# Splitting the first slice of a chunk's second half into high and low parts, with its batch's last slice turned in PSUM

## What was changed

The first slice of a step's second batch is no longer multiplied as fp32, but split like the others. Exceptions (`two_full`) are the last stage (the 32 steps of the LAST visits) and the steps of the first three row blocks (of 1024 rows) whose y isn't known yet (42 steps); the other 126 steps are changed. In a changed second batch GpSimd makes the low parts of slices 0 to 2 (before: 1 to 3), so it still has three; slice 3 is turned into the PSUM buffer and its low part is VectorE's, as in every first batch. The subtraction for that buffer stands on VectorE between the next batch's two turns. Split operands are kept for seven of a chunk's eight slices in place of six; the fp32 operand of the second batch's first slice is kept as well, where `two_full` needs it. The scratch for GpSimd's transfers is set to 4096.

```diff
-SPLITS = BATCH - 1
+SPLITS = SLICES - 1
+BY_POOL = (BATCH - 2, BATCH - 1)
+FULL2_PAIRS = 3
+FULL2_Y = 4
...
-    def by_vector(n):
-        return n % 2 == 0
+    def two_full(n):
+        v, c, _, known = batches[n]
+        kind, i, _ = visits[v]
+        return kind == LAST if kind != FIRST else i < FULL2_PAIRS and not known
+
+    def has_full(n):
+        return n % PER_CHUNK == 0 or two_full(n)
+
+    def in_psum(n):
+        return n % PER_CHUNK == 0 or not two_full(n)
+
+    psums = [sum(in_psum(m) for m in range(n)) for n in range(TOTAL + 1)]
+
+    def slices(n):
+        first = 1 if has_full(n) else 0
+        return first, first + BY_POOL[n % PER_CHUNK]
...
-        high = sb("high", [P, HIGHS, SPLITS, ROWS], F32R)
-        x_full = sb("x_full", [P, CHUNKS * FULLS, F])
+        high = [sb(f"high{k}", [P, BY_POOL[k] + 1, ROWS], F32R) for k in range(HIGHS)]
+        x_full = sb("x_full", [P, CHUNKS, F])
...
             def turn(n):
...
-                m = SPLITS if by_vector(n) else BATCH
+                m = BATCH - 1 if in_psum(n) else BATCH
                 view = adj_in[:, q % RING, :, :].rearrange("p g (s c) -> p s g c", c=QUAD)
                 nc.vector.transpose(turned[t][:, 0:m, :].rearrange("p s (g r) -> p s g r", r=QUAD),
                                     view[:, k * BATCH:k * BATCH + m, :, :]).then_inc(turned_ready, 1)
-                if by_vector(n):
+                if n > 0 and in_psum(n - 1):
+                    low_of_psum(n - 1)
+                if in_psum(n):
                     if n > 0:
-                        dve.wait_ge(low_ps_ready, n // 2)
+                        dve.wait_ge(low_ps_ready, psums[n])
                     nc.vector.transpose(turned_ps[:, :].rearrange("p (g r) -> p g r", r=QUAD),
                                         view[:, k * BATCH + m, :, :]).then_inc(turned_ps_ready, 1)
-                else:
-                    low_of_psum(n - 1)
...
             def heighten(n):
...
-                    if by_vector(n):
-                        act.wait_ge(low_ps_ready, n // 2)
+                    if in_psum(n - HIGHS):
+                        act.wait_ge(low_ps_ready, psums[n - HIGHS + 1])
                 act.wait_ge(turned_ready, n + 1)
-                nc.scalar.copy(high[:, n % HIGHS, parts, :],
-                               turned[t][:, 1:1 + parts.stop, :]).then_inc(high_ready, 1)
-                if by_vector(n):
-                    act.wait_ge(turned_ps_ready, n // 2 + 1)
-                    nc.scalar.copy(high[:, n % HIGHS, SPLITS - 1, :], turned_ps[:, :]).then_inc(high_ps_ready, 1)
+                nc.scalar.copy(high[n % HIGHS][:, 0:s1 - s0, :], turned[t][:, s0:s1, :]).then_inc(high_ready, 1)
+                if in_psum(n):
+                    act.wait_ge(turned_ps_ready, psums[n + 1])
+                    nc.scalar.copy(high[n % HIGHS][:, s1 - s0, :], turned_ps[:, :]).then_inc(high_ps_ready, 1)
...
             def highs(n):
...
-                for to, (full, split), begins_here, _ in here:
-                    nc.tensor.matmul(to, full[:, k, :], turned[t][:, 0, :], start=begins_here, stop=False)
+                if has_full(n):
+                    for to, (fulls, split), begins_here, _ in here:
+                        nc.tensor.matmul(to, fulls[k], turned[t][:, 0, :], start=begins_here, stop=False)
...
-                for s in range(SPLITS):
-                    if s == SPLITS - 1 and by_vector(n):
-                        pe.wait_ge(high_ps_ready, n // 2 + 1)
-                    for to, (full, split), _, _ in here:
+                s0 = slices(n)[0]
+                for s in range(s0, BATCH):
+                    if s == BATCH - 1 and in_psum(n):
+                        pe.wait_ge(high_ps_ready, psums[n + 1])
+                    for to, (fulls, split), _, _ in here:
                         for u in (1, 0):
-                            last = nc.tensor.matmul(to, split[:, k * SPLITS + s, u, :], high[:, n % HIGHS, s, :],
+                            last = nc.tensor.matmul(to, split[:, k * BATCH + s - 1, u, :], high[n % HIGHS][:, s - s0, :],
                                                     start=False, stop=False)
...
-    nc = _bacc.Bacc("TRN2", target_bir_lowering=False, num_devices=1)
+    nc = _bacc.Bacc("TRN2", target_bir_lowering=False, num_devices=1, dynamic_dma_scratch_size=4096)
```

More of the change, by code:

```diff
@@ L124, in bass_adj_resnorm @@
     BLOCKS = N // ROWS
-    FULLS = PER_CHUNK
     LOAD = 16 * QUADS
@@ L212, in bass_adj_resnorm @@
         YC = CHUNKS - 1
-        y_bytes = YC * PER_CHUNK * SPLITS * 2 * F * 4
+        y_bytes = YC * SPLITS * 2 * F * 4
         slot_bytes = BATCH * ROWS * 4
         at = (nc.sbuf_base + 31) // 32 * 32
-        x_bytes = CHUNKS * PER_CHUNK * SPLITS * 2 * F * 4
+        x_bytes = CHUNKS * SPLITS * 2 * F * 4
         x_at = at + y_bytes + SLOTS * slot_bytes
         sb("slab", [P, (y_bytes + SLOTS * slot_bytes + x_bytes) // 4])
-        y_split = nc.alloc_sbuf_tensor_at("y_split", [P, YC * PER_CHUNK * SPLITS, 2, F], F32R, offset=at)
+        y_split = nc.alloc_sbuf_tensor_at("y_split", [P, YC * SPLITS, 2, F], F32R, offset=at)
         x_raw = nc.alloc_sbuf_tensor_at("x_raw", [P, CHUNKS, SLICES, F], F32, offset=at)
+        raw_bytes = CHUNKS * SLICES * F * 4
+        assert FULL2_PAIRS * SPLITS * 2 * F * 4 <= raw_bytes
+        x_full2 = nc.alloc_sbuf_tensor_at("x_full2", [P, CHUNKS, F], F32, offset=at + raw_bytes)
         turned = [nc.alloc_sbuf_tensor_at(f"turned{t}", [P, BATCH, ROWS], F32, offset=at + y_bytes + t * slot_bytes)
@@ L226, in bass_adj_resnorm @@
         adj_in = sb("adj_in", [P, RING, GROUPS, CCOLS])
-        high = sb("high", [P, HIGHS, SPLITS, ROWS], F32R)
-        x_full = sb("x_full", [P, CHUNKS * FULLS, F])
-        x_split = nc.alloc_sbuf_tensor_at("x_split", [P, CHUNKS * PER_CHUNK * SPLITS, 2, F], F32R, offset=x_at)
+        high = [sb(f"high{k}", [P, BY_POOL[k] + 1, ROWS], F32R) for k in range(HIGHS)]
+        x_full = sb("x_full", [P, CHUNKS, F])
+        x_split = nc.alloc_sbuf_tensor_at("x_split", [P, CHUNKS * SPLITS, 2, F], F32R, offset=x_at)
+        y_last2 = nc.alloc_sbuf_tensor_at("y_last2", [P, F], F32, offset=x_at + (BATCH - 1) * 2 * F * 4)
         tiles_at = x_at + x_bytes // CHUNKS
@@ L235, in bass_adj_resnorm @@
         normed1 = nc.alloc_sbuf_tensor_at("normed1", [P, TILES, F], F32, offset=tiles_at + (PARTS + 1) * ROWS * 4)
-        y_full = sb("y_full", [P, YC * FULLS, F])
+        y_full = sb("y_full", [P, YC, F])
+        y_full2 = sb("y_full2", [P, YC - FULL2_Y, F])
         x_sum = sb("x_sum", [P, 2, SLICES])
@@ L285, in y_of @@
             if c < YC:
-                return (y_full[:, c * FULLS:(c + 1) * FULLS, :],
-                        y_split[:, c * PER_CHUNK * SPLITS:(c + 1) * PER_CHUNK * SPLITS, :, :])
-            return x_of(0)
+                return ((y_full[:, c, :], y_full2[:, c - FULL2_Y, :] if c >= FULL2_Y else None),
+                        y_split[:, c * SPLITS:(c + 1) * SPLITS, :, :])
+            split = x_split[:, 0:SPLITS, :, :]
+            return (x_full[:, 0, :], y_last2[:, :]), split
         def x_of(c):
-            return (x_full[:, c * FULLS:(c + 1) * FULLS, :],
-                    x_split[:, c * PER_CHUNK * SPLITS:(c + 1) * PER_CHUNK * SPLITS, :, :])
+            return (x_full[:, c, :], x_full2[:, c, :]), x_split[:, c * SPLITS:(c + 1) * SPLITS, :, :]
         adj_loaded = [sem(f"adj_loaded{s}") for s in range(RING)]
@@ L404, in _ @@
                         sp.wait_ge(turned_ready, n + 1)
+                        if in_psum(n):
+                            sp.wait_ge(turned_ps_ready, psums[n + 1])
                         load_adj(sp, (0, 1), q)
@@ L423, in low_of_psum @@
                 t = n % SLOTS
-                dve.wait_ge(high_ps_ready, n // 2 + 1)
-                nc.vector.tensor_tensor(low[t][:, SPLITS, :], turned_ps[:, :],
-                                        high[:, n % HIGHS, SPLITS - 1, :].bitcast(F32),
+                dve.wait_ge(high_ps_ready, psums[n + 1])
+                nc.vector.tensor_tensor(low[t][:, BATCH - 1, :], turned_ps[:, :],
+                                        high[n % HIGHS][:, BY_POOL[n % PER_CHUNK], :].bitcast(F32),
                                         ALU.subtract).then_inc(low_ps_ready, 1)
@@ L506, in low_of_y @@
                     s, d = 2 * t + half, e * TILES + t
-                    if s % BATCH:
-                        o = s // BATCH * SPLITS + s % BATCH - 1
+                    if s > 0 and (i, s) != (YC, BATCH):
                         last = nc.vector.scalar_tensor_tensor(
-                            y_of(i)[1][:, o, 1, :], nat[:, t, :], dinv_all[:, d:d + 1],
-                            y_of(i)[1][:, o, 0, :].bitcast(F32), ALU.mult, ALU.subtract)
+                            y_of(i)[1][:, s - 1, 1, :], nat[:, t, :], dinv_all[:, d:d + 1],
+                            y_of(i)[1][:, s - 1, 0, :].bitcast(F32), ALU.mult, ALU.subtract)
                 last.then_inc(y_low, 1)
```

(33 more changed lines are left out.)

## What the kernel has to compute

```python
def reference(x, adj, h, W, b):
    x = layernorm(x + 0.9 * (adj @ x) + 0.1 * h)
    fc = x @ W + b
    d = adj.sum(axis=1)
    s = 1 / (sqrt(d) + 1e-8)
    return layernorm(x + (adj * s[:, None] * s[None, :]) @ fc)
```

## The kernel as it stood

| | before |
|---|---|
| median of 3 runs | 1628.44 us (1627.45 to 1629.12) |
| the profiled execution's own time | 1630.27 us |
| its span | 1628.5 us |
| PE busy | 1571.0 us (96%), 5984 instructions |
| DVE busy | 1178.9 us (72%) |
| ACT busy | 755.9 us (46%) |
| POOL busy | 1303.4 us (80%) |
| granted TensorE clock | 0.995 |
| HBM | 276 GB/s over the span; 308 between 100 and 300 us, 243 between 700 and 900 us |

### Profiler output for the unedited kernel

One profiled execution on the slowest core, in us unless ns is written; L12 is line 12 of the kernel. 1 busy time (PEld: TensorE's weight loads), 2 busy tenths in 40 slices (PEclk: granted clock), 3 DMA queues, 4 the chain that ended last, 5 costly groups with the idle time before them and its releaser, 6 DMA issues.

```text
span 1628.5 us, 17360 instructions
## 1 busy us (share of the span) xinstructions
PE 1571.0 (96%) x5984; PEld 1097.7 (67%) x5984; DVE 1178.9 (72%) x1353; ACT 755.9 (46%) x1171; POOL 1303.4 (80%) x640
## 2 busy tenths in 40 slices
PE   4899899999999999999999999999999999999997
PEld 2566577777777777777777777767777777666564
DVE  4878988787676666656586768676665776888886
ACT  4665554454444443433353435344433443456566
POOL 5999999798776777657587779687776787799997
PEclk9999999999999999999999999999999999999999
DMA  9999999999999999999999999999999999999995
GB/s 287 332 326 311 292 321 305 287 304 274 264 266 264 247 239 253 219 236 217 236 255 273 302 252 307 257 305 255 262 274 261 259 274 268 296 324 339 334 318 162
DMA packets 446263, 450.10 MB, mean 276 GB/s; under 512 B 17248, under 2 KB 440416, under 8 KB 446176
## 3 DMA queue, kind: packets, MB, share of 16 engines
q1 hardware_dynamic: 220352, 213.54, 51.8%
q10 hardware_dynamic: 216608, 211.84, 51.0%
q0 software_dynamic: 9216, 23.61, 4.8%
HBM read 438.44 MB, written 10.49 MB: 276 GB/s over the span
## 4 chain that ended last, share of the span: by engine, by line
PE 75%; POOL 9%; DMA 8%; DVE 4%; ACT 2%; issue 1%; ACTq 1%
PE acc L903 35%; PE acc L894 22%; PE acc L915 17%; POOL low L742 6%; DMA x_raw<-in_x_dram 4%; DMA adj_in<-in_adj_dram 3%; DVE turned L439 2%; POOL out_dram L794 1%; ACT x_raw L571 1%; PE nat L950 1%; ACTq L366 1%; ACT high L591 1%; DVE x_sum L418 1%; PE nat L924 0%; PE side L942 0%
## 5 line engine op out<-in xcount | busy, mean ns | idle before, releaser
L742 POOL TENSOR_TENSOR low<-turned,high 128x1024 fp32r<-128x1024 f32 (+1 forms) x400 | 1172.2, 2950 | 293.9 <-ACT high L591 292.0
L439 DVE STREAM_TRANSPOSE turned<-adj_in 128x1536 f32<-128x1536 f32 (+1 forms) x400 | 814.5, 2036 | 354.2 <-PE acc L915 296.8
L591 ACT CAST high<-turned 128x1024 fp32r<-128x1024 f32 (+1 forms) x400 | 506.0, 1265 | 820.4 <-PE acc L903 504.4
L903 PE MATMUL acc<-high,x_split 128*128 128x512 f32 x1728 | 597.8, 460 | 15.9 <-ACT high L591 15.9
L903 PEld LDWEIGHTS acc<-high,x_split 128*128 128x128 f32 x1728 | 326.4, 190 | 213.5 <-issue 115.8
L903 PE MATMUL acc<-high,y_split 128*128 128x512 f32 x1344 | 426.6, 426 | 0.0
L903 PEld LDWEIGHTS acc<-high,y_split 128*128 128x128 f32 x1344 | 251.9, 188 | 103.8 <-issue 44.4
L894 PE MATMUL acc<-turned,x_full 128*128 128x512 f32 x576 | 298.2, 599 | 17.2 <-DVE turned L439 17.2
L915 PE MATMUL acc<-low,x_split 128*128 128x512 f32 x864 | 283.0, 394 | 8.1 <-POOL low L742 8.0
L915 PE MATMUL acc<-low,y_split 128*128 128x512 f32 x672 | 227.0, 392 | 3.4 <-POOL low L742 3.4
L894 PE MATMUL acc<-turned,y_full 128*128 128x512 f32 x448 | 228.6, 592 | 0.0
(11 more groups left out here) (71 smaller groups left out, 474.1 us busy)
## 6 DMA issues: line engine op xcount, KB each, us to landing
adj_in<-in_adj_dram SPq DMA_DIRECT2D x398, 512.0 KB, 9.3
adj_in<-in_adj_dram ACTq DMA_DIRECT2D x398, 512.0 KB, 11.7
part_scratch<-normed POOLq DMA_DIRECT2D x19, 256.0 KB, 7.1
resid<-in_x_dram POOLq DMA_DIRECT2D x64, 64.0 KB, 6.7
h_in<-in_L_gnn_h_dram POOLq DMA_DIRECT2D x64, 64.0 KB, 6.6
part_in<-part_scratch POOLq DMA_DIRECT2D x16, 256.0 KB, 6.7
out_dram<-normed POOLq DMA_DIRECT2D x40, 64.0 KB, 5.8
x_raw<-in_x_dram SPq DMA_DIRECT2D x16, 128.0 KB, 11.1
```

Of the source, the lines that this page charges most:

```text
L439: nc.vector.transpose(turned[t][:, 0:m, :].rearrange("p s (g r) -> p s g r", r=QUAD), view[:, k * BATCH:k * BATCH + m, :, :]).then_inc(tur ...
L591: nc.scalar.copy(high[:, n % HIGHS, parts, :], turned[t][:, 1:1 + parts.stop, :]).then_inc(high_ready, 1)
L742: nc.gpsimd.tensor_tensor(low[t][:, 1:1 + parts.stop, :], turned[t][:, 1:1 + parts.stop, :], high[:, n % HIGHS, parts, :].bitcast(F32), AL ...
L903: last = nc.tensor.matmul(to, split[:, k * SPLITS + s, u, :], high[:, n % HIGHS, s, :], start=False, stop=False)
```

## A guess before measuring

The prediction took TensorE's matmuls to bound the middle and the adjacency load both ends. From 1628 us it took 31 saved and added 6 given back: 1603 us, range 1595 to 1619.

## Measured

New time over old: 0.9769, so faster.

| | before | after |
|---|---|---|
| median | 1628.61 us (4 runs, 1627.45 to 1629.12) | 1590.70 us (4 runs, 1589.59 to 1595.39) |
| ratio | | 0.9769, 95% interval 0.9750 to 0.9789 |
| the profiled execution's own time, its span | 1630.27, 1628.5 us | 1589.90, 1588.1 us |
| PE busy | 1571.0 us, 5984 matmuls | 1535.6 us, 6166 matmuls |
| DVE busy | 1178.9 us (72%) | 1278.5 us (81%) |

The kernel is 37.9 us faster (34 to 41 by the interval).

The account below looks back on a forecast made before the run.

Parts of the forecast that it names:

- The mechanism of the forecast: Mid-kernel, where TensorE is busy 200 of 200 us: three fp32r matmuls (0.684 us) replace one fp32 matmul (0.855 us), 182 times.
- The saving for each replacement: On TensorE in the 126 changed batches: 0.17 us saved per replaced fp32 matmul, 31 us for 182.
- What is given back: Added turns, subtractions and copies, some 100 us of VectorE and 73 of ScalarE, were to cost 6 us.
- the waits that the forecast expected: In runs of single-target batches, TensorE (2.7 us a batch) waits a little for VectorE (3.1 us), GpSimd or the load.
- the four buffers: Buffering that was to even out most of the waits in runs of single-target batches; no separate size given.
- The ways to slower: PSUM chain or smaller scratch: 0.4 us in each of 126 batches costs 50 us, giving 1647 us; chance of slower 0.08.
- The chain of turn, subtraction, turn and copy through the one PSUM buffer: Now in every batch, it might delay the last slice; 0.4 us in each of 126 batches would cost 50 us.
- The smaller scratch: Scratch for GpSimd's own transfers might stall GpSimd; 0.4 us in each of 126 batches would cost 50 us.

## Review

### Why the change gained more than was forecast

The mechanism of the forecast held: TensorE bounds the kernel between its load-bound ends, three fp32r matmuls are cheaper than one fp32 matmul, and so the time falls by the difference for every matmul replaced. This is the main cause of the measured 37.9 us, and it was shown from both sides. With the old TensorE stream put back in the changed kernel, the new work of VectorE and ScalarE kept, the time was 1628.16 us, 1.0003 of the kernel before. With only TensorE's stream changed and the other engines' work as it had been, it was 1589.67, against 1590.70 with the whole change. The step that failed was the size of two terms, and both erred to the same side.

- **The saving for each replacement: forecast 0.17 us, measured 0.206.** The forecast took 0.228 us for an fp32r matmul from six of them in a row, and 5.81 us for a two-target batch from one period; what was left for each of the two fp32 matmuls was 0.855. The next period in the very rows it quoted was 5.85 us, the median of the 50 such batches in the middle stretch is 5.847, and matmuls far from an fp32 one start every 0.227 us. By these numbers the fp32 matmul costs (5.847 - 18 x 0.227) / 2 = 0.88 us with two targets and 2.947 - 9 x 0.227 = 0.90 with one, and the replacement saves 0.20 and 0.22. The forecast used the price from two targets for the single targets too. The error of 0.035 is small against either price, but a sixth of their difference: some 6 us over 182 replacements. Part of the cost doesn't even lie in the fp32 record: the next eight or nine fp32r matmuls start 0.231 to 0.232 us apart on average in place of 0.227, and this goes away with the fp32 matmul. Nor was the short period chance noise. The batch that the forecast took, at 703.11 us, stands right behind eight small matmuls for a finished row block:

```profile
702.22 1.06 PE L950 MATMUL nat<-w_sb,acc_sb 128*128 128x128 f32 x8
```

The six batches that stand behind such matmuls take 5.809 to 5.815 us, the other 44 take 5.846 to 5.847.

- **What is given back: forecast 6 us, measured 1 to 2.** The forecast saw that VectorE would need 3.1 us for each batch, and TensorE only 2.7 with one target, and expected waits. Between the opening of the fourth row block and the last stage the added work cost 1.7 us (980.9 against 979.2 without it), and the whole kernel 1.0. Batch by batch, all of the 1.7 us lies in two places, at 817 to 847 and 961 to 981 us. Both begin in the same way: VectorE works on a layer norm first and turns a slice late, and the copy and the matmul follow late.

```profile
816.02 0.85 DVE L493 BATCH_NORM_STATS2 bn<-nat 128x6 f32<-128x128 f32 x4
816.91 0.39 DVE L497 BATCH_NORM_AGGREGATE side<-bn 128x2 f32<-128x6 f32 x4
817.21 1.75 DVE L468 STREAM_TRANSPOSE turned<-adj_in 128x1536 f32<-128x1536 f32 x1
819.07 1.48 ACT L618 CAST high<-turned 128x1536 fp32r<-128x1536 f32 x1 [1.47 <-DVE turned L468]
820.69 2.08 PE L931 MATMUL acc<-high,x_split 128*128 128x512 f32 x8 [0.37 <-ACT high L618]
```

So the waits that the forecast expected do exist, but in two places alone. That the four buffers even the rest out was named in the forecast, and given too small a weight. That VectorE gets ahead while a two-target batch holds TensorE for 5 us and more is a likely reason; no run here tried it.

- **The ways to slower.** The chain of turn, subtraction, turn and copy through the one PSUM buffer did not delay the last slice: no wait for that copy stands among TensorE's waits in the middle stretch, and in its changed batches the last slice's first matmul starts 0.226 to 0.231 us behind the one before it, with the chain as without it. The smaller scratch alone, in the kernel before, gave 1629.21 us, 1.0007 (0.9997 to 1.0016): no stall, and no gain.
- **The sum with the measured terms.** 35.1 us for the 170 replacements of the middle stretch, 2.4 for the other 12 at 0.20, less 1.7: 35.8 of the 37.9. The 2 us that are left lie inside the interval (34 to 41). They may belong to the last stage, which took 231.7 and 232.1 us in two traces with the new stream and 233.5, 235.2 and 236.3 in three with the old one; whether the stage really gains, and how, was not tried.

TensorE's price by rows, 0.88 to 0.90 us for an fp32 matmul against 0.227 for an fp32r one, is a ratio of 3.9 to 4.0. The Trainium skill says in "FP8 and Floating Point Precision", section "TensorE Precision Notes", that true FP32 takes four passes through the array; the traces agree in the ratio, though they show two records of 0.428 us for each fp32 matmul and not four. An estimate by that page, three passes in place of four, is a saving of a quarter of the fp32 price, 0.22 us, which is what a batch with one target gave.

GpSimd's subtractions took 3510 and 2403 ns after the change and 3503 and 2397 before, with 126 more subtractions on VectorE that read one operand from PSUM. The Trainium skill says in "SBUF — State Buffer", section "SBUF: two separate sides", that VectorE and GpSimd exclude each other on a shared pair of ports, VectorE when it runs in a two-port mode, or with two SBUF inputs while GpSimd reads SBUF. These lengths agree with it, since the new subtraction has only one SBUF input; no run here gave VectorE a slice's subtraction with two, so the other side of the rule isn't shown.

### What to carry to other kernels

Where TensorE's records leave no gap over a long stretch, cost a change of its stream by the median period of whole batches of each kind, old against new, and not by a difference of two prices taken from one period: the difference is small, and one period that was 0.04 us short in 5.85, as it stood right behind other small matmuls, took several us off the forecast. Work added to another engine was nearly free there, with that engine's busy share well below TensorE's: some 100 us more of VectorE (68% to 81% of the middle stretch) cost 1.7 us, in the two places where VectorE had a layer norm to do as well. Look in the trace for the place where the wait would arise before pricing it.

### What the runs showed of the hardware that was not expected

An fp32 matmul slows the fp32r matmuls behind it. In a single-target batch of the kernel before, the matmuls from the second high one on start 0.233, 0.236, 0.224, 0.231, 0.236, 0.228 and 0.232 us apart, by the median over the batches of the middle stretch; with two targets the same order comes after a first 0.235. In changed batches, with no fp32 matmul in front, it is 0.227. The pairs of a two-target batch of the kernel before show it, 0.47, 0.45, 0.47, 0.46 and 0.45 us apart, where the changed batch at 712.78 us in the kernel after has 0.45 to 0.46 throughout:

```profile
818.23 0.63 PE L903 MATMUL acc<-high,y_split 128*128 128x512 f32 x2
818.70 0.62 PE L903 MATMUL acc<-high,x_split 128*128 128x512 f32 x2
819.15 0.62 PE L903 MATMUL acc<-high,y_split 128*128 128x512 f32 x2
819.62 0.62 PE L903 MATMUL acc<-high,x_split 128*128 128x512 f32 x2
820.08 0.62 PE L903 MATMUL acc<-high,y_split 128*128 128x512 f32 x2
820.53 0.39 PE L915 MATMUL acc<-low,x_split 128*128 128x512 f32 x1
```

With the fp32 matmul put back, and nothing else, the same pattern came back in the same batches. Ten changed batches of the middle stretch show it without an fp32 pair of their own: they stand right behind four small fp32 matmuls, the turning of finished rows, and take 2.63 and 5.12 us in place of 2.50 and 4.99. What makes the pattern was not tried.

TensorE's periods repeat to a nanosecond, if batches right behind such small matmuls are kept apart: in the middle stretch of two kernels all but 4 of 360 such batches lie within 1 ns of the median of their kind. The medians of the four kinds of batch were 2.947, 3.627, 5.167 and 5.847 us in the kernel before, and the same four numbers in the kernel with the old stream and the new work of VectorE and ScalarE. So a difference of 0.02 us between the medians of one kind is a finding there and not noise.
